# Layer 0's aggregate of a four-layer graph network: one fp32 product against two float32r products of a split h

**Profiler page.** How to read it: one execution, slowest core, us unless ns; L and a number is a source line. 1 busy time by engine, 2 the same in 40 slices (tenths; PEclk the granted TensorE clock), 3 DMA queues, 4 the chain that set the end, 5 groups by cost and what they waited for, 6 DMA issues and landing times.

```text
span 1107.4 us, 16854 instructions
## 1 busy us (share of the span) xinstructions
PE 1034.0 (93%) x5782; PEld 680.8 (61%) x5782; DVE 584.3 (53%) x1740; ACT 444.0 (40%) x762; POOL 157.9 (14%) x182
## 2 busy tenths in 40 slices
PE   6977788799998999899999999999899998999998
PEld 3455566555544555588888888874456996555443
DVE  6978989810686101476667667655356237200133
ACT  6501556510445200566666666653345425400000
POOL 0000000000034000232333200015456021000000
PEclk9999988899999999999999999999999999999999
DMA  5003688870020010444454400053001060100010
GB/s 173 1 0 94 175 273 263 262 258 0 1 76 1 0 38 1 143 141 140 140 152 129 150 17 2 1 200 136 0 1 48 1 232 1 39 1 0 20 38 36
DMA packets 73096, 93.62 MB, mean 85 GB/s; under 512 B 7169, under 2 KB 63176, under 8 KB 73022
## 3 DMA queue, kind: packets, MB, share of 16 engines
q1 hardware_dynamic: 73022, 92.62, 26.6%
HBM read 58.00 MB, written 34.60 MB: 84 GB/s over the span
## 4 chain that ended last, share of the span: by engine, by line
PE 82%; DVE 8%; issue 5%; ACT 4%; DVEq 1%; DMA 0%; SPq 0%; ACTq 0%
PE PS L784 8%; PE PS L801 8%; PE PS L752 8%; PE PS L597 8%; PE PS L945 8%; PE PS L564 7%; PE PS L980 6%; PE PS L721 5%; PE PS L620 5%; PE PS L536 3%; PE PS L707 2%; DVE HT L1116 2%; PE PS L900 2%; PE PS L927 2%; PE PS L645 2%
## 5 line engine op out<-in xcount | busy, mean ns | idle before, releaser
L564 PE MATMUL PS<-HT,R 125*128 125x313 bf16 x636 | 129.0, 348 | 31.9 <-DVE HT L1116 13.2
L1241 DVE CUSTOM_DVE_ANT_0 HT<-PS,CD 128x1250 f32<-128x1250 f32 (+1 forms) x80 | 116.4, 1455 | 63.4 <-issue 63.4
L564 PEld LDWEIGHTS PS<-HT,R 125*128 x636 | 95.6, 172 | 65.8 <-issue 53.5
L1566 ACT ACTIVATE HT<-HT,soft 128x1250 f32<-128x1250 f32 (+1 forms) x80 | 107.1, 1339 | 10.5 <-DVE soft L1244 3.4
L784 PE MATMUL PS<-K,HT 128*128 128x128 f32 (+2 forms) x800 | 102.1, 275 | 1.8 <-ACT HT L1566 0.8
L1546 ACT COPY R<-PS 128x512 f32<-128x512 f32 (+1 forms) x120 | 64.5, 572 | 96.0 <-PE PS L784 95.9
L752 PE MATMUL PS<-R 64*128 64x512 f32 (+3 forms) x480 | 94.8, 526 | 3.1 <-DVE soft L1241 3.1
L784 PEld LDWEIGHTS PS<-K,HT 128*128 128x128 f32 (+2 forms) x800 | 84.8, 140 | 17.3 <-issue 14.6
L801 PE MATMUL PS<-R 128*64 128x128 f32 (+2 forms) x1600 | 94.2, 273 | 0.1
L1456 ACT COPY X<-PS 128x626 f32<-128x626 f32 x80 | 52.2, 696 | 93.6 <-PE PS L564 91.8
L801 PEld LDWEIGHTS PS<-R 128*64 128x64 f32 (+1 forms) x1600 | 84.8, 137 | 6.6 <-issue 5.8
(11 more groups left out here) (223 smaller groups left out, 1377.0 us busy)
## 6 DMA issues: line engine op xcount, KB each, us to landing
edge_parts<-X SPq DMA_DIRECT2D x160, 156.5 KB, 2.9
R<-edge_parts SPq DMA_DIRECT2D x60, 156.5 KB, 2.4
CD<-edge_sums SPq DMA_DIRECT2D x1, 6250.0 KB, 21.3
CD<-edge_parts SPq DMA_DIRECT2D x10, 469.5 KB, 3.9
BC<-edge_parts SPq DMA_DIRECT2D x30, 156.5 KB, 2.4
CD<-edge_parts SPq DMA_DIRECT2D x3, 1565.0 KB, 12.1
edge_sums<-R SPq DMA_DIRECT2D x20, 156.5 KB, 3.0
R<-edge_parts SPq DMA_DIRECT2D x18, 155.5 KB, 2.5
```

The lines of the kernel that those rows point to most:

```text
L564: return mm(bank(b0 + h, QUART), stat, hot, start=first, stop=True, skip_group_check=True)
L1241: ve.tensor_tensor_reduce(Pb[s][a][0:n], PS[0:n, a * N:(a + 1) * N], cd[0:n, t, :], 1.0, -3e38, ALU.add, ALU.max, soft[0:n, s, a:a + 1]).t ...
L1566: sc.activation(Pb[s][a][0:n], Pb[s][a][0:n], ACT.Exp, bias=soft[0:n, s, 2 + a:3 + a], accum_out=zsum[0:n, z + a:z + a + 1]).then_inc(sem( ...
```

**Starting point.**

- time, median of 3 runs: 1110.79 us (1108.08 to 1111.28)
- profiled execution: time, span: 1109.41 us, 1107.4 us
- TensorE matmul busy: 1034.0 us (93%)
- VectorE, ScalarE, GpSimd busy: 584.3, 444.0, 157.9 us
- chain that ended last, by engine: PE 82%, DVE 8%, issue 5%, ACT 4%
- 200 to 220 us (last windows): PE busy 15.75 us, granted clock 0.86, DMA share 0.88
- 240 to 262 us (aggregate): PE busy 22.00 us of 22, granted clock 1.00, DMA share 0.30
- 283 to 304 us (aggregate, last pass): PE busy 21.00 us of 21, DVE 16.28, ACT 13.29
- 304 to 325 us (product with W2): PE busy 19.52 us of 21, DVE 17.66

**Reference program.**

```python
# x (1250, 512) float32, src and dst (40000,) int32; h = relu(layernorm(x))
agg = segment_sum(h[dst], src, num_segments=1250)
h1 = (1.0 + eps) * h + agg
h1 = relu(h1 @ W1.T + b1)
h1 = h1 @ W2.T + b2
x = x + layernorm(h1) * gamma + beta
```

**Patch.** H is split into an upper part, which ScalarE rounds to float32r, and a lower part, the difference, made by VectorE (by GpSimd for the first 128 features). The counts are loaded into a float32r view of the same tile, and each of the 120 products becomes two float32r products, upper and lower part against the counts. The diagonal is no longer changed in the counts: the node's own row enters by 40 fp32 products with the identity times 1 + eps (`own_rows`). Rows whose degree is over 4096 (up to 16) are ranked by two small products, selected, and fetched from HBM with five indirect transfers by GpSimd; the part of their counts below the upper bits enters by 12 further float32r products (`rest_of_counts`). For this H is also stored to HBM during the building of the windows, whose rows are stored with their padding. The degree sums write to an unused place and one waits for the other; the saving and putting back of the diagonal fall away.

```diff
+        cd_r = single("counts_r", [P, T, N], cd_at, 0)
+        counts = cd_r[:, :, :].bitcast(F32)
+        unused = WA[:, T * P:T * P + N // 2].bitcast(BF16)
+        LO0 = 3200
+        h_hi = [single("h_hi0", [P, T, P], wa_at, 0)] + [single("h_hi%d" % f, [P, T, P], r0_at, 6372 + 2592 * f) for f in (1, 2, 3)]
+        h_lo = [single("h_lo0", [P, T, P], ht_at, LO0)] + [single("h_lo%d" % f, [P, T, P], r0_at, (10260, 12852, 2308)[f - 1])
+                                                          for f in (1, 2, 3)]
+        rest_r = single("rest_r", [64, NQ], r0_at, 15444)
+        h_heavy = single("h_heavy", [64, D], r0_at, 18004)
...
-                sp.dma_start(cd[:, t, 3 * QUART:N], c[:, 3, 0:LASTQ]).then_inc(sem("c_in%d" % (t % 2)), 16)
+                sp.dma_start(counts[:, t, 3 * QUART:N], c[:, 3, 0:LASTQ]).then_inc(sem("c_in%d" % (t % 2)), 16)
...
+                if w == 58:
+                    sp.dma_start(KH, A["k1"][:, NK1 + 2 * NW:NK1 + 2 * NW + NH]).then_inc(sem("x_in"), 16)
+                    sp.wait_ge(sem("l0_h"), T)
+                    sp.dma_start(dram_h[0:(T - 1) * P, :].rearrange("(t p) f -> p t f", p=P), H[:, 0:T - 1, :]).then_inc(sem("w_out"), 16)
+                    sp.dma_start(dram_h[(T - 1) * P:N, :], H[0:rows(T - 1), T - 1, :]).then_inc(sem("w_out"), 16)
...
+            def heavy_ranks():
+
+                pe.wait_ge(sem("h_dve"), 5)
+                mm(bank(6)[:, 0:T], KH[:, H_TRI:H_TRI + P], flag, start=True, stop=False, skip_group_check=True)
+                mm(bank(6)[:, 0:T], K1[:, K_ONES:K_ONES + P], cum, start=False, stop=True, skip_group_check=True)\
+                    .then_inc(sem("heavy_ps"), 1)
+
+            def heavy_rows():
+
+                pe.wait_ge(sem("h_dve"), H_TOP - 2)
+                for t in range(T):
+                    i = mm(bank(7)[0:SLOTS_H, 0:1], sel[:, t, :], KH[:, H_ROW + t:H_ROW + t + 1], start=t == 0, stop=t == T - 1)
+                i.then_inc(sem("heavy_ps"), 1)
+
+            def own_rows(f):
+
+                for t in range(T):
+                    n = rows(t)
+                    o = (3 * (f % 2) + t // 4) * BANK + t % 4 * P
+                    mm(PS[:, o:o + n], H[0:n, t, f * P:(f + 1) * P], epsI[0:n, 0:n], start=False, stop=False,
+                       skip_group_check=True)
+
+            def rest_of_counts(f):
+
+                for j, (s0, sn) in enumerate(CH):
+                    i = mm(bank(3 * (f % 2) + j, sn), h_heavy[:, f * P:(f + 1) * P], rest_r[:, s0:s0 + sn], start=False,
+                           stop=True, skip_group_check=True)
+                i.then_inc(sem("l0_agg_ps"), 1)
+
             for f in range(KF):
                 b0 = 3 * (f % 2)
                 if f >= 2:
                     pe.wait_ge(sem("l0_h1_ev"), f - 1)
+                pe.wait_ge(sem("h_dve" if f else "h_pool"), (3, 2, 4, 7)[f])
                 for t in range(T):
                     if f == 0:
-                        pe.wait_ge(sem("eps"), t + 1)
-                    for j, (s0, sn) in enumerate(CH):
-                        i = mm(bank(b0 + j, sn), H[0:rows(t), t, f * P:(f + 1) * P], cd[0:rows(t), t, s0:s0 + sn],
-                               start=t == 0, stop=t == T - 1, skip_group_check=True)
-                    if f == KF - 1 or t == T - 1:
+                        pe.wait_ge(sem("deg"), t + 1)
+                    if f == 1 and t == 2:
+                        heavy_rows()
+                    for h in (h_hi[f], h_lo[f]):
+                        for j, (s0, sn) in enumerate(CH):
+                            i = mm(bank(b0 + j, sn), h[0:rows(t), t, :], cd_r[0:rows(t), t, s0:s0 + sn],
+                                   start=t == 0 and h is h_hi[f], stop=False, skip_group_check=True)
+                    if f == KF - 1:
                         i.then_inc(sem("l0_agg_ps"), 1)
+                if f == 0:
+                    heavy_ranks()
+                if f == 1:
+                    own_rows(0)
+                    pe.wait_ge(sem("h_dve"), H_TOP + 1)
+                    pe.wait_ge(sem("h_pool"), H_POOL)
+                    rest_of_counts(0)
+                if f >= 1:
+                    own_rows(f)
+                    rest_of_counts(f)
...
-            def own_block(t):
-                return cd[0:rows(t), t, t * P:t * P + rows(t)]
-
-            dve.wait_ge(sem("l0_h"), T)
-            for t in range(T):
-                n = rows(t)
-                dve.wait_ge(sem("deg"), t + 1)
-                link(ve.tensor_copy(self_cols[0:n, t * P:t * P + n], own_block(t)))
-                ve.tensor_tensor(own_block(t), own_block(t), epsI[0:n, 0:n], ALU.add).then_inc(sem("eps"), 1)
-            for t in range(T):
-                n = rows(t)
-                ve.tensor_scalar(hasedge[0:n, t:t + 1], deg[0:n, t:t + 1], 1.0, None, ALU.min)
-                link(ve.tensor_scalar(invdeg[0:n, t:t + 1], deg[0:n, t:t + 1], 1.0, None, ALU.max))
-                i = ve.reciprocal(invdeg[0:n, t:t + 1], invdeg[0:n, t:t + 1])
-            link(i)
-
-            def restore(t):
+            def low_part(f):
+
+                dve.wait_ge(sem("h_hi"), 2 * f + 2)
+                for t0, t1, n in ((0, T - 1, P), (T - 1, T, rows(T - 1))):
+                    ve.tensor_tensor(h_lo[f][0:n, t0:t1, :], H[0:n, t0:t1, f * P:(f + 1) * P], h_hi[f][0:n, t0:t1, :],
+                                     ALU.subtract).then_inc(sem("h_dve"), 1)
+
+            low_part(1)
+            low_part(2)
+            dve.wait_ge(sem("deg"), T)
+            dve.wait_ge(sem("x_in"), 8 * 16)
+            link(ve.tensor_scalar(flag, deg[:, :], HEAVY, None, ALU.is_gt))
+            link(ve.tensor_tensor(before, flag.unsqueeze(1).to_broadcast([P, T, T]),
+                                  KH[:, H_BEFORE:H_BEFORE + T * T].rearrange("p (t u) -> p t u", t=T), ALU.mult))
+            ve.tensor_reduce(cum, before, AX.X, ALU.add).then_inc(sem("h_dve"), 1)
+            low_part(3)
+            ve.tensor_scalar(hasedge[:, :], deg[:, :], 1.0, None, ALU.min)
+            link(ve.tensor_scalar(invdeg[:, :], deg[:, :], 1.0, None, ALU.max))
+            link(ve.reciprocal(invdeg[:, :], invdeg[:, :]))
+            dve.wait_ge(sem("heavy_ps"), 1)
+            link(ve.scalar_tensor_tensor(slot, bank(6)[:, 0:T], 1.0, flag, ALU.add, ALU.mult))
+            ve.tensor_tensor(sel, slot.unsqueeze(2).to_broadcast([P, T, SLOTS_H]),
+                             KH[:, H_SLOT:H_SLOT + SLOTS_H].unsqueeze(1).to_broadcast([P, T, SLOTS_H]), ALU.is_equal)\
+                .then_inc(sem("h_dve"), 1)
+            dve.wait_ge(sem("heavy_ps"), 2)
+            ve.tensor_tensor(row_of, bank(7)[0:SLOTS_H, 0:1].to_broadcast([SLOTS_H, 5]), KH[0:SLOTS_H, H_OFF:H_OFF + 5],
+                             ALU.add).then_inc(sem("h_dve"), 1)
+            dve.wait_ge(sem("heavy_in"), 16 * 5)
+            ve.tensor_scalar(top_bits.bitcast(I32), got_c.bitcast(I32), KEEP, None, ALU.bitwise_and).then_inc(sem("h_dve"), 1)
+            link(ve.tensor_copy(h_heavy[0:SLOTS_H, :], got_h))
+            ve.tensor_tensor(h_heavy[32:32 + SLOTS_H, :], got_h, h_heavy[0:SLOTS_H, :], ALU.subtract)
+            dve.wait_ge(sem("h_dve"), H_TOP)
+            ve.tensor_tensor(rest_r[0:SLOTS_H, :].rearrange("p (q n) -> p q n", q=4), got_c, top_bits, ALU.subtract)\
+                .then_inc(sem("h_dve"), 1)
+
+            def mask(t):
+
+                n = rows(t)
                 dve.wait_ge(sem("l0_agg_ps"), KF + t)
-                ve.tensor_copy(own_block(t), self_cols[0:rows(t), t * P:t * P + rows(t)]).then_inc(sem("eps"), 1)
-
-            def mask(t):
-
-                n = rows(t)
                 dve.wait_ge(sem("lnc_raw"), t + 1)
-                link(ve.tensor_scalar(cd[0:n, t, :], cd[0:n, t, :], -0.5, 2 * EMPTY, ALU.add, ALU.mult))
+                link(ve.tensor_scalar(cd[0:n, t, :], counts[0:n, t, :], -0.5, 2 * EMPTY, ALU.add, ALU.mult))
                 ve.tensor_tensor(cd[0:n, t, :], cd[0:n, t, :], lnc_raw[t % 4][0:n], ALU.min).then_inc(sem("lnc"), 1)
 
-            for t in range(T):
-                restore(t)
-                if t >= 1:
-                    mask(t - 1)
+            for t in range(T - 1):
+                mask(t)
...
-                sc.activation(cd[0:n, t, :], cd[0:n, t, :], ACT.Copy, accum_out=deg[0:n, t:t + 1]).then_inc(sem("deg"), 1)
+                if t > 0:
+                    act.wait_ge(sem("deg"), t)
+                sc.activation(unused[0:n], counts[0:n, t, :], ACT.Copy, accum_out=deg[0:n, t:t + 1]).then_inc(sem("deg"), 1)
+
+            def high_part(f):
+
+                if f == 0:
+                    act.wait_ge(sem("l0_h"), T)
+                for t0, t1, n in ((0, T - 1, P), (T - 1, T, rows(T - 1))):
+                    sc.copy(h_hi[f][0:n, t0:t1, :], H[0:n, t0:t1, f * P:(f + 1) * P]).then_inc(sem("h_hi"), 1)
...
+                if w == 50:
+                    high_part(0)
+            high_part(1)
+            high_part(2)
             degrees(T - 2)
+            high_part(3)
```

(112 more changed lines are left out.)

**Estimate beforehand.** TensorE, busy almost without a gap from 220.2 to 304 us, was taken as the bound. 84 - 43 - 8.5 - 2 - 5 - 6 - 2 = 17.5 us saved gave 1093 us, range 1084 to 1109.

**After the run.** Run time stayed within half a per cent, down by 0.36%.

| | before | after |
|---|---|---|
| time, median of 12 runs each | 1110.49 us (1108.08 to 1113.08) | 1106.3 us (1103.92 to 1109.67) |
| ratio, 95% interval | | 0.9964 (0.9952 to 0.9976) |
| span of the profiled execution | 1107.4 us | 1104.2 us |
| TensorE matmul busy | 1034.0 us | 1019.6 us |
| mean granted clock | 0.983 | 0.973 |

What follows compares the result with a forecast made beforehand.

Steps and rivals of the forecast that it cites:

- The products: Aggregate on TensorE, 220.2 to 304 us: 40 passes with float32r products take 43 us instead of 84.
- The rival: In the aggregate, 226-column products fall to fp32's four cycles per column: +22 us, about 1110 us; chance one in four.
- Own rows and remainder: Added TensorE work in the aggregate: 40 own-row products, 8.5 us, and 12 products for the heavy rows, 2 us.
- The wait for the last degree sum: First pass can't end before the last tile of counts, its degree sum starting at 234.2 us: about 5 us idle.
- The heavy rows: In the aggregate, ranks, selection and five indirect transfers hold TensorE another 6 us.
- The masks: Behind the stage, masks of 2.3 us a tile on VectorE no longer hide, delaying the next evictions about 2 us.
- The clock: In the aggregate, the clock falls as in the bf16 stretch, 0.86 at 200 to 220 us: +10 us.
- the slower case: Aggregate: short products at fp32's rate (+22 us), fallen clock (+10 us) and equally long heavy chain: about 1125 us; slower 0.09.

Runs made afterwards that it cites:

- run 21: Not a follow-up run: the words say that ranks, selection, five indirect transfers and arithmetic take 21 us from the last degree sum.

**Why the gain was a quarter of the forecast.**

**Main cause.** The change saves 4.2 us instead of 17.5 because the aggregate can't end earlier than a side chain lets it, and that chain starts late. From the last degree sum the ranks, the selection, five indirect transfers and the arithmetic behind them run 21 us before even the first of four passes can be closed. The sum itself came 6.6 us later than before, at 242.2 instead of 235.6 us, because the building of the windows got longer by that much. The two lie beside each other and beside TensorE's work, so that one alone gives little. Taking away the window lag alone brought 0.7 us (0.9958 against 0.9964; TensorE waited 6.4 us for the chain instead), leaving out the chain alone 3.2 us (0.9935), and both 11.4 us (0.9861, 1093.65 us). The intervals are 1.3 to 2.7 us to each side, so the first two sizes are rough; that the two effects don't add (a gap of 0.0068, or 7.5 us) is clear of them. In all five kernels that keep the chain the product with W2 began 34.9 to 37.3 us after the first product that uses the chain's last input: 34.9 in the changed kernel, and in the others, where the clock was down for 3.4 to 5.1 us of it, 36.5 to 37.3.

The 11.4 us aren't all waits. In the traces the start of the product with W2 moved by 12.6 us, from 298.3 to 285.7. Of this, 5.3 are the earlier start of the first product, 1.5 a shorter wait for the last degree sum, and 1.7 the products for ranks and selection and the wait behind them. The rest, about 4 us, goes with the clock, which within the aggregate was down for 3.4 us instead of 13.2. That it stayed up because the chain and the lag were gone is not shown.

**The products.** Forecast: 43 us for the 240 float32r products in place of 84, from one cycle per column and about 0.107 us for a piece of 226 columns. Right in kind: three products take 0.577 us at full clock, 46.2 us in all, so 3 us too few. The starts of single products in the changed kernel's timeline show which of them was mis-sized:

```profile
270.19 0.27 PE L683 MATMUL PS<-counts_r,h_hi 128*128 128x226 f32 x1
270.29 0.40 PE L683 MATMUL PS<-counts_r,h_lo 128*128 128x512 f32 x1
270.53 0.50 PE L683 MATMUL PS<-counts_r,h_lo 128*128 128x512 f32 x2
```

The 226-column product holds TensorE for about 0.106 us, as forecast; one of 512 columns for 0.23 to 0.24 us instead of 0.213. The rival, four cycles per column for the short piece (22 us more), is refuted by the 0.106 us.

**Own rows and remainder.** Forecast 8.5 + 2 us; measured 4 x 2.4 + 4 x 0.77 = 12.7 us. Right in kind, 2 us short.

**The wait for the last degree sum.** The forecast let the aggregate start at 220 us and wait about 5 us for the last degree sum, starting at 234.2 us. The wait was 3.45 us, but from 238.8 us on, since both its ends had moved. This is the first step that failed: the times of the kernel before were kept for everything ahead of the aggregate, and the windows ended 6.6 us later. By the end of the last eviction, moving GpSimd's subtraction of the lower part of the first 128 features alone took back 3.1 us, moving the store of H to HBM alone 5.6 us, and both 6.7 us. These are single traces, and they differ by up to 4 us at the 50th eviction already, at about 176 us, ahead of anything that was moved. Counted from there, the windows lost on the kernel before 7.0 us in the changed kernel, 5.7 with the subtraction moved, 1.0 with the store moved, and gained 1.9 with both moved. So the store is by far the larger part. What held TensorE for 4.4 us behind the store no row names; it stood still for 4.2 and 4.3 us at the same place in the two other kernels that had the store and the subtraction amid the windows, while its longest stand in the windows behind 180 us was 2.6 us in those with the store moved. What stalled VectorE is visible: four compares that take 0.93 us took 3.71 us beside the subtraction. In the Trainium skill, SBUF — State Buffer, section "Who interferes with whom", says that VectorE in a two-port mode and GpSimd exclude each other at a shared pair of ports for a whole instruction; the trace agrees as far as it goes, the compares having lost 2.8 us beside a subtraction of 3.3 us. The padded rows of the windows' stores, 160.0 KB instead of 156.5, cost nothing that shows: with both moves the last eviction ended at 220.0 us, against 220.1 before.

**The heavy rows.** Forecast: ranks, selection and five indirect transfers hold TensorE another 6 us. As a wait this was near in three kernels, 5.4 to 6.4 us (with the store moved, with both moves, and with own-row products in the wait for the last degree sum), and far off with the subtraction moved, 2.2 us, and in the changed kernel, 0.3 us. As a term of a sum it was the second step that failed. A chain that starts at the last degree sum and lasts 21 us isn't added to the passes, it runs beside them; much of what else costs TensorE time in the first two passes vanishes in it, and what is saved there is mostly returned. That is why filling a wait with 2.4 us of own-row products brought nothing (0.9974), and why the moves needed the chain to be gone. The chain isn't free of TensorE either: its selection stands in TensorE's order behind products of the second pass, and VectorE waited 4.1 us for it at half clock and 1.6 us at full clock; with own-row products in the earlier wait and the clock up, the chain lasted 19.6 us instead of 21.1.

**The masks.** Forecast: 2 us given back behind the stage. The lead over the kernel before was 7.6 us where the product with W2 begins and 5.4 us some 30 us later, so 2.2 us. The first eviction of that product came 7.9 us after the product's start, against 3.8 before; the changed kernel's timeline shows VectorE's masks in front of it:

```profile
301.74 0.81 DVE L1280 TENSOR_SCALAR CD<-counts_r 128x1250 f32<-128x1250 f32 x1
302.58 1.46 DVE L1281 TENSOR_TENSOR CD<-CD,R 128x1250 f32<-128x1250 f32 x1
303.96 0.80 DVE L1280 TENSOR_SCALAR CD<-counts_r 128x1250 f32<-128x1250 f32 x1
304.80 1.46 DVE L1281 TENSOR_TENSOR CD<-CD,R 128x1250 f32<-128x1250 f32 x1
306.17 0.68 DVE L1312 TENSOR_TENSOR R<-PS,BC 128x512 f32<-128x512 f32 x1
```

**The clock.** Forecast only as part of the slower case, as in the dense bf16 stretch. It did cost time, and otherwise than thought. It fell to 1.2 GHz not in dense float32r products but in or just after waits: 1.1 us after a wait of 3.45 us in the changed kernel (for 10.2 us, about 4 us lost), and in the wait for the remainder's input in others. With the chain out and both moves made it fell once in the four passes, for 3.4 us from 221.4 us, at the end of a wait for GpSimd's subtraction. In the changed kernel much of this loss was hidden under the chain: where the clock stayed up through the second pass, TensorE waited 5.4 us instead of 0.3. By the mean granted clock, TensorE spent about 60 us of the execution at half clock (1104.2 x 2 x 0.027) against 38 before. In 28 runs of the kernel before, 0.01 of mean clock went with 5 us, so the 0.010 between the two profiles stands for some 5 us; this is a relation between runs and no experiment took the clock away by itself, so its own share stays open. In the Trainium skill, TensorE: Matmul & The Clock Gate, section "What's actually happening", calls the throttled state the default, which activity releases; falls that come with waits agree with it.

The account of the traces before and after, with rounded terms: 17.5 us forecast, less 6.6 (windows), 5.5 (clock in the aggregate), 5.4 (products, own rows, remainder) and 2.2 (clock behind it, 13.6 us at half clock after 305 us against 6.8), plus 5.6 for waits that were forecast longer (11 against 3.45 + 0.3 and 1.6 for ranks and selection), gives 3.4; the spans differ by 3.2. It adds up what each term measured in the one trace; it doesn't say what taking one away would bring, since the windows, the clock and the chain cover one another.

**What to carry to other kernels.**

Before adding up what a faster product saves, write down what its inputs hang on: a side chain that starts at the last input and must end before the first result can be closed bounds the stage, however short the products are. Count what the new preparation costs where it is put, too: work for an "idle" engine and a transfer slipped into a busy stretch here cost the stretch before 6.6 us. Obstacles that lie side by side have to be taken away together to be seen: one alone gave 0.7 us, the other 3.2, both 11.4. And before the ends of a stretch are compared between two traces, compare its starts: here up to 4 us of difference stood there before the moved work began.

**What the runs showed of the hardware.**

- A float32r product ran at about one cycle per column with 512 columns and with no penalty in kind with 226: at full clock the next product started after 0.23 to 0.24 us and after 0.106 us (their columns at 2.4 GHz make 0.213 and 0.094). Three products (512, 512, 226) started every 0.577 us, where the three in fp32 took 2.1 us.
- Its weight loads lasted 190 ns, as fp32's had.
- GpSimd's work stalled VectorE also on small tiles: a 16x512 subtraction on VectorE took 3.00 us beside a 16x1252 one of GpSimd (2.74 us), while 16x1252 alone took VectorE 1.45 us.
- Each indirect transfer of 16 rows cost GpSimd 0.9 to 1.1 us and followed the last by 1.2 to 1.4 us; five took 5.9 us to issue. The data of the last was used 1.1 us after its issue with the transfer engines idle (share 0.01), and 4.4 us after with them busy until then (share 1.05 at 249 us, 0.52 at 253 us).
- With a store of 2.56 MB put into the windows the DMA share from 197 to 203 us was 1.04 instead of 0.91 with it moved, and the windows took 6 to 8 us longer.
